# Quaternion attention and mixture-of-experts layer: bias additions one head group later, projection work cut into smaller pieces in more gaps

**Profiler page.** One profiled execution on the slowest core, in us unless ns is written; L12 is line 12 of the kernel. 1 busy time (PEld: TensorE's weight loads), 2 busy tenths in 40 slices (PEclk: granted clock), 3 DMA queues, 4 the chain that ended last, 5 costly groups with the idle time before them and its releaser, 6 DMA issues. The chain is left out here.

```text
span 3802.2 us, 72202 instructions
## 1 busy us (share of the span) xinstructions
PE 3574.0 (94%) x27674; PEld 1585.8 (42%) x27674; DVE 2776.0 (73%) x7453; ACT 2534.1 (67%) x2967; POOL 1027.0 (27%) x1690
## 2 busy tenths in 40 slices
PE   2799999999999999999999659999999999999998
PEld 1233333333333333333332136666666666666665
DVE  8678778877887788778873357776777777777776
ACT  0799999999999999999999623333333333333332
POOL 4332333333333323332331122222222211122220
PEclk7899999999999999999999879999999999999999
DMA  3333333333333333333331143333333433333331
GB/s 82 70 70 70 71 81 82 70 71 81 82 66 75 82 79 62 81 81 80 62 79 34 47 87 90 90 90 90 90 90 90 90 90 90 90 85 87 85 85 48
DMA packets 600887, 296.85 MB, mean 78 GB/s; under 512 B 482384, under 2 KB 583392, under 8 KB 600544
## 3 DMA queue, kind: packets, MB, share of 16 engines
q1 hardware_dynamic: 575024, 222.10, 26.6%
q0 software_dynamic: 18432, 67.12, 7.6%
q10 hardware_dynamic: 7088, 3.02, 0.3%
HBM read 140.14 MB, written 34.60 MB: 46 GB/s over the span
## 5 line engine op out<-in xcount | busy, mean ns | idle before, releaser
L409 ACT ACTIVATE prob<-psS 128x1024 f32<-128x1024 f32 x2048 | 1945.8, 1026 | 191.0 <-PE psS L707 180.3
L719 PE MATMUL psO<-prob,v_stat 128*32 128x512 f32 x8192 | 1093.1, 606 | 30.7 <-ACT prob L409 30.7
L1081 ACT ACTIVATE sig<-psG,unscale 128x512 f32<-128x512 f32 x384 | 263.9, 687 | 877.2 <-PE psG L1372 876.8
L707 PE MATMUL psS<-qk 64*128 64x512 f16 x4096 | 776.2, 385 | 50.3 <-DMA qk<-parts 26.5
L707 PEld LDWEIGHTS psS<-qk 64*128 64x128 f16 x4096 | 197.1, 93 | 1035.2 <-ACT prob L409 958.9
L1158 DVE TENSOR_TENSOR hid<-hid 128x512 f16<-128x512 f32 x384 | 294.3, 766 | 415.5 <-ACT hid L1060 415.5
L1372 PE MATMUL psG<-xT,w_f 128*128 128x512 f16 x2304 | 561.5, 380 | 23.3 <-DVE w_f L1152 23.3
L1384 PE MATMUL psD<-w_f,hid 128*128 128x256 f16 x4608 | 565.6, 273 | 0.9 <-DVE hid L1158 0.9
L1372 PE MATMUL psU<-xT,w_f 128*128 128x512 f16 x2304 | 560.0, 379 | 0.0
L1384 PEld LDWEIGHTS psD<-w_f,hid 128*128 128x128 f16 x4608 | 450.8, 98 | 134.8 <-DVE hid L1158 1.2
L1372 PEld LDWEIGHTS psU<-xT,w_f 128*128 128x128 f16 x2304 | 225.6, 98 | 272.2 <-issue 0.6
(11 more groups left out here) (189 smaller groups left out, 3462.7 us busy)
## 6 DMA issues: line engine op xcount, KB each, us to landing
spread<-comb_rows POOLq DMA_DIRECT2D x128, 512.0 KB, 10.4
x_tile<-in_L_attn_x SPq DMA_DIRECT2D x64, 256.0 KB, 3.4
y<-in_L_attn_x SPq DMA_DIRECT2D x16, 1024.0 KB, 7.1
x<-y SPq DMA_DIRECT2D x16, 1024.0 KB, 4.3
x_scaled<-x SPq DMA_DIRECT2D x32, 512.0 KB, 15.5
xb<-x SPq DMA_DIRECT2D x32, 512.0 KB, 11.0
out<-yb SPq DMA_DIRECT2D x32, 512.0 KB, 2.9
qk<-parts SPq DMA_TRANSPOSE x128, 4.6
```

Source lines behind the costliest of these rows:

```text
L409: nc.scalar.activation(prob[:, n % 8, :], psS[:, n % 2, :], ACT.Exp, scale=DH ** -0.5 / (QS * QS)).then_inc(exp_done, 1)
L707: mm = pe.matmul(psS[:, n % 2, 512 * e:512 * e + 512], qk[r, par, 1, pair, P * s:P * s + P], qk[r, par, 0, pair, 512 * h:512 * h + 512], s ...
L719: mm = pe.matmul(psO[32 * j:32 * j + 32, h, :], vstat[:, s, j].rearrange("p a d -> p (a d)"), prob[:, (4 * s + 2 * h + j // 2) % 8, 512 * ...
L1081: nc.scalar.activation(sig[:, c % 2, :], psG[:, c % 2, :], ACT.Silu, scale=unscale[:, 0:1]).then_inc(sig_done, 1)
```

**Starting point.**

| | before |
|---|---|
| median time of the runs | 3806.19 us |
| time of the profiled execution | 3803.89 us |
| its span | 3802.2 us |
| mean granted TensorE clock | 0.977 |
| TensorE, matmul busy | 3574.0 us (94%) |
| VectorE busy | 2776.0 us (73%) |
| ScalarE busy | 2534.1 us (67%) |
| GpSimd busy | 1027.0 us (27%) |
| exponentials (L409), busy and idle before | 1945.8 us, 191.0 us |
| first and last start of scores (L707) | 116.6 us, 2147.7 us |

**Reference program.**

```python
q = quat_norm(quat_linear(x, qW, qb))
k = quat_norm(quat_linear(x, kW, kb))
v = quat_linear(x, vW, vb)                       # 16 heads of 16 features
scores = einsum('bthd,bshd->bhts', q, k) * scale
scores = scores + mean(sin(J[:T])) * 0.1
attn = softmax(scores)
out = quat_linear(einsum('bhts,bshd->bthd', attn, v), oW, ob)
x = layernorm(x + out)
```

**Patch.** The bias additions go from the first head group to the second. "qk a" is done as four quarters in gaps 0 to 3 (before: halves in 0 and 2). "out 0" goes from gaps 3 and 4 to 4 and 5, "qk b" from halves in 6 and 8 to a half in 7 and quarters in 8 and 9, "out 1" from 9 and 10 to 10 and 11, and "v" from halves in 12 and 14 to a half in 12 and quarters in 13 and 14. At a batch's start TensorE no longer waits for all turned q|k tiles at once: for the first half of them ahead of the first scores, for the rest ahead of the third.

```diff
-        PIECES = {0: "qk a", 2: "qk a", 3: "out 0", 4: "out 0", 6: "qk b", 8: "qk b", 9: "out 1", 10: "out 1", 12: "v", 14: "v"}
-        PART = {0: 0, 2: 1, 3: 0, 4: 1, 6: 0, 8: 1, 9: 0, 10: 1, 12: 0, 14: 1}
+        PIECES = {0: ("qk a", (0,)), 1: ("qk a", (1,)), 2: ("qk a", (2,)), 3: ("qk a", (3,)), 4: ("out 0", (0,)), 5: ("out 0", (1,)), 7: ("qk b", (0, 1)), 8: ("qk b", (2,)), 9: ("qk b", (3,)), 10: ("out 1", (0,)), 11: ("out 1", (1,)), 12: ("v", (0, 1)), 13: ("v", (2,)), 14: ("v", (3,))}
...
-                if hg == 0:
+                if hg == 1:
                     pool.wait_ge(y_loaded, b * 16 + 16)
                     for s in range(ST):
                         nc.gpsimd.tensor_tensor(ysb[:, par, s], ysb[:, par, s], bo[:], ALU.add).then_inc(y_biased, 1)
...
-            def project(slot, tiles, buf, banks, done, part=None):
-
-                for c in range(4) if part is None else (2 * part, 2 * part + 1):
+            def project(slot, tiles, buf, banks, done, part=range(4)):
+
+                for c in part:
...
-                if part != 0:
+                if 3 in part:
                     mm.then_inc(done, 1)
...
-                piece, part = PIECES[slot], PART.get(slot)
-                opens = part != 1
+                piece, part = PIECES[slot]
+                opens = 0 in part
...
-                        out_proj(n, hp, two[k], part)
+                        out_proj(n, hp, two[k], part[0])
...
-                if hg == 0:
-                    for k in range(2):
-                        pe.wait_ge(turned[k], 16 * (b * 4 + 4))
                 for s in range(ST):
                     for j in range(4):
+                        if hg == 0 and s == 0 and j in (0, 2):
+                            for k in range(2):
+                                pe.wait_ge(turned[k], 16 * (b * 4 + (4 if j else 2)))
                         scores(g, hg, par, s, j, first)
```

**Predicted.** In the attention ScalarE's exponentials run almost back to back, so its 74.3 us of waits for scores were about all to win. 35 + 20 + 2 - 14 = 43 us off 3806 gave 3763 us, 8 in 10 between 3740 and 3784.

**After the run.** Faster: a run takes 0.51% less time than it did.

The changed kernel took 3784.26 us (median of four runs, 3782.91 to 3785.19), the kernel before 3803.27 us beside it (3799.41 to 3807.53). The ratio is 0.9949, 95% interval 0.9932 to 0.9967: about 19 us faster, where 43 us were forecast and 3740 us was given as the low and 3784 us as the high end.

The account below looks back on a forecast made before the run.

Parts of the forecast that it names:

- The late staging: Second head group of each batch: GpSimd, waiting for y, staged values late and ScalarE stood idle; 35 us to be won.
- Levelling the gaps with quarters of a projection: Attention gaps: quarters win 20 us of the 38 us of short ScalarE losses and some smaller unlisted idle time.
- The divided wait: At a batch's start: worth some 2 us, once, in the first batch.
- The later ends: Pieces end about 1.95 us later, so they may wait for VectorE at v and the next group's start; 14 us charged.
- VectorE's late take of v: Third and fourth group: v taken 1.94 us ahead of the next group's first piece, which then waits perhaps 0.9 us.
- The wait of v's piece for VectorE's add: The add ended 2.1 us ahead of the v piece; with one gap less TensorE may just wait; within the 14 us.

**Why the prediction was wrong.**

The change was forecast to take 43 us off, to 3763 us; it took 19 us off, to 3784.26 us, just above the range. The direction and the gains came out about as forecast. What failed is the cost: 14 us were charged for projection pieces that end a gap (one of the 16 places in a head group where TensorE does other work between scores, some 1.9 us apart) later, and it was near three times that.

The main cause of the measured gain is that GpSimd's bias additions left the first head group. There they waited about 10 us for y and ended after the second group had begun, so that group's values were staged late. Moved alone, they took the kernel from 3803.86 to 3763.16 us, 41 us. The main cause of the small size of the gain is that the projection pieces end a gap later: VectorE then has no time left at the end of three head groups in four. The new places of the pieces, with the divided wait at the batch's start, put 21 us back (3763.16 to 3784.26 us). With finer pieces that end in the old gaps, and everything else as in the changed kernel, it took 3764.48 us, so the 20 us belong to the later ends. The steps of the forecast, one by one:

- **The late staging, 35 us forecast.** Right. The second head group went from 33.58 to 31.19 us with the additions moved alone, 2.4 us a batch or 36 of the 41 us in 15 batches.
- **Levelling the gaps with quarters of a projection, 20 us forecast.** About right for the changed kernel: a head group that nothing holds up takes 30.8 to 30.9 us in it and 31.2 us before, 0.3 to 0.4 us in each of 64, or some 20 us. It does not come with finer pieces as such: with the table that keeps the old ends a group still takes 31.2 us, and ScalarE still waits three times in it, 0.25 us each, behind its three remaining half projections, where the changed kernel has two.
- **The divided wait (the first scores need only the first half of the turned q|k tiles), 2 us forecast.** About right, though it was not run alone: the first exponential starts at 105.3 in place of 117.3 us, but the first group takes 42.2 in place of 31.6 us, so 1.4 us stay.
- **The later ends, 14 us forecast.** This step failed. Against an undisturbed group of 30.92 us, the first group of a batch takes 0.83, the third 1.09 and the fourth 0.77 us more; that is 2.7 us a batch, 40 us in 15. Two things were wrong in the term. First, its size: a wait of 0.9 us was forecast from VectorE's late take of v in the third and the fourth group, but 14 us pay for one such wait a batch (0.9 x 15 = 13.5), and two would be 27 us. The lateness measured behind these two groups, in the fourth and in the next first group, is 1.6 us a batch, 24 us. In the fourth group it is the forecast wait, 0.67 us at the piece. The first group of a batch waits in another place than the one forecast: its value product waits for VectorE's transposition behind the layer norm's last step. Second, the third group's wait, 1.09 us a batch or 16 us, was not foreseen at all. The wait of v's piece for VectorE's add, which the 14 us were also to cover, hardly came: all waits of projection pieces for an add are 3.2 us.
- **The third group's wait comes from the very additions that were moved.** TensorE's first projection piece of that group waits 0.99 us for VectorE to take v. I had looked only for time on GpSimd in the second group. It has that, but in its 5.98 us of additions VectorE's operations on the norms take 0.63 to 0.72 us in place of 0.23 to 0.29 us, and VectorE is some 2.7 us a batch longer busy (2814.5 us against 2771.7 us with the additions narrowed to one column, over 16 batches). With the bias left out of all columns but one, VectorE had v 1.9 us ahead of that piece, the third group fell from 32.01 to 30.80 us and the kernel from 3784.26 to 3765.19 us: 19 us. With the pieces in their old places the same slow operations cost nothing, since VectorE has v 0.73 us ahead of the next piece. So this wait takes both, GpSimd beside VectorE and pieces a gap later.

The Trainium skill has the mechanism of the slow operations, in SBUF — State Buffer, "Who interferes with whom": VectorE's second pair of ports is also GpSimd's, VectorE contends for it in a 2-port mode or with two inputs in SBUF while GpSimd reads SBUF, and "Whoever issues first gets the shared pair for the whole instruction". The trace agrees: an addition takes 0.72 to 0.92 us, VectorE's operations beside it come out about one for each addition, at 0.63 to 0.72 us, while the add of an output projection in the same stretch, which has one operand in PSUM, kept its 0.68 us.

**What to carry to other kernels.**

When work is moved on an engine that seems to have time, look at what the others do in the stretch where it lands: here the moved additions cost VectorE 2.7 us a batch, which was free or cost 19 us depending on its margin there. Before pieces are shifted by a gap, read the margin of every consumer behind them (here 0.7 to 2.2 us against a gap of 1.9 us), not only of the first that comes to mind. And try the parts of a change one by one: one line of this one gave 41 us, and the rest gave 21 us back.

**What was not expected of the hardware.**

A pause of TensorE can cost more than its length. In the kernel before, TensorE paused 2.41 us in the second head group that begins at 1041 us, the granted clock stayed at 1.00, and ScalarE waited 2.15 us. In the next batch the pause in the same place was shorter, 2.01 us, but the granted clock behind it fell to 0.50 (1.2 GHz) in the window from 1175 us, and ScalarE waited three times, 1.94, 0.68 and 0.89 us. The windows around it (busy time of TensorE, its weight loads, VectorE, ScalarE and GpSimd, then granted clock, DMA share, GB/s):

```profile
1171.00:1173.10 2.10, 0.15 (x2) 0.00 (x0) 0.32 (x1) 1.84 (x2) 2.10 (x6) 1.00 0.26 56
1173.10:1175.00 1.90, 1.84 (x16) 0.65 (x18) 0.00 (x0) 0.22 (x1) 1.90 (x13) 0.79 0.00 0
1175.00:1177.00 2.00, 2.00 (x16) 0.78 (x16) 0.90 (x2) 1.32 (x2) 0.31 (x2) 0.50 0.00 0
1177.00:1179.00 2.00, 2.00 (x20) 0.56 (x16) 1.83 (x6) 1.11 (x2) 0.00 (x0) 0.84 0.00 0
```

So the same stall costs 2 us in some batches and 3.5 us in others. With the pieces moved and the additions left in the first group the pause was 4.30 us, the clock was 0.50 right behind it, and ScalarE waited 5.38 us; the second head group's mean went from 33.58 to 36.65 us and the kernel from 3803.86 to 3850.52 us, though the additions began only 1.9 us later against it.
